# Half units of seven accumulating products in every slot, and two of four lower parts on GpSimd

**Trace summary.** One profiled execution on the slowest core, in us unless ns is written; L12 is line 12 of the kernel. 1 busy time (PEld: TensorE's weight loads), 2 busy tenths in 40 slices (PEclk: granted clock), 3 DMA queues, 4 the chain that ended last, 5 costly groups with the idle time before them and its releaser, 6 DMA issues.

```text
span 2193.5 us, 32778 instructions
## 1 busy us (share of the span) xinstructions
PE 2031.6 (93%) x11862; PEld 1168.3 (53%) x11862; DVE 1684.8 (77%) x2850; ACT 1094.7 (50%) x1663; POOL 1106.4 (50%) x788
## 2 busy tenths in 40 slices
PE   6889899999989999899999999899998999989997
PEld 3534344455545555555555555555554555546665
DVE  7897878779788788778788787887878878864444
ACT  5866454454544454454543655445454545433332
POOL 2457740455555454555445464554555545454446
PEclk9999999999999999999999999999999999999999
DMA  8557346352462433734354433635246243363332
GB/s 327 212 193 238 116 151 168 144 190 96 139 164 93 166 117 99 179 122 130 115 135 136 159 109 119 147 125 181 88 133 169 92 157 110 98 163 123 118 101 78
DMA packets 267265, 312.58 MB, mean 143 GB/s; under 512 B 181344, under 2 KB 191712, under 8 KB 265312
## 3 DMA queue, kind: packets, MB, share of 16 engines
q1 hardware_dynamic: 267104, 310.48, 45.8%
HBM read 221.02 MB, written 47.19 MB: 122 GB/s over the span
## 4 chain that ended last, share of the span: by engine, by line
PE 44%; DVE 30%; issue 10%; ACT 7%; POOL 6%; DMA 2%; SPq 1%; DVEq 0%; POOLq 0%; ACTq 0%
PE PF L1109 9%; PE PF L1111 8%; PE PF L1110 8%; DVE H L2230 5%; PE PD L1196 4%; PE PD L1198 4%; PE PD L1197 4%; POOL ring L2584 3%; DVE st L1873 2%; DVE PF L2210 1%; DVE W2S L2224 1%; POOL ring L2508 1%; DVE W2S L2240 1%; DVE ring L2250 1%; ACT H L1588 1%
## 5 line engine op out<-in xcount | busy, mean ns | idle before, releaser
L1109 PE MATMUL PF<-XF,WS 128*128 128x512 f16 x1778 | 680.8, 383 | 52.2 <-ACT PF L1540 20.8
L1110 PE MATMUL PF<-XF,WS 128*128 128x512 f16 x1778 | 679.2, 382 | 0.0
L1111 PE MATMUL PF<-XF,WS 128*128 128x512 f16 x1778 | 678.9, 382 | 0.0
L2584 POOL TENSOR_TENSOR ring<-ring,W2S 128x512 f32<-128x512 f32 x288 | 443.9, 1561 | 245.0 <-DVE W2S L2240 193.4
L1196 PE MATMUL PD<-W2S,H 128*128 128x256 f16 x1512 | 413.4, 273 | 23.1 <-DVE W2S L2240 20.0
L1197 PE MATMUL PD<-W2S,H 128*128 128x256 f16 x1512 | 413.2, 273 | 0.0
L1198 PE MATMUL PD<-W2S,H 128*128 128x256 f16 x1512 | 413.2, 273 | 0.0
L1109 PEld LDWEIGHTS PF<-XF,WS 128*128 128x128 f16 x1778 | 174.4, 98 | 267.1 <-issue 52.0
L1111 PEld LDWEIGHTS PF<-XF,WS 128*128 128x128 f16 x1778 | 174.9, 98 | 212.7 <-issue 5.1
L1110 PEld LDWEIGHTS PF<-XF,WS 128*128 128x128 f16 x1778 | 175.1, 99 | 152.1 <-issue 9.1
L1540 ACT ACTIVATE PF<-PF 128x512 f32<-128x512 f32 x127 | 73.8, 581 | 339.7 <-DVE W2S L2224 169.2
(11 more groups left out here) (362 smaller groups left out, 3492.9 us busy)
## 6 DMA issues: line engine op xcount, KB each, us to landing
WS<-wscr SPq DMA_DIRECT2D x112, 896.0 KB, 4.9
W2S<-w2f SPq DMA_DIRECT2D x196, 256.0 KB, 2.7
ring<-x SPq DMA_DIRECT2D x56, 256.0 KB, 5.9
wscr<-WS SPq DMA_DIRECT2D x16, 896.0 KB, 4.3
out<-ring SPq DMA_DIRECT2D x56, 256.0 KB, 3.1
RAW<-w13t SPq DMA_DIRECT2D x16, 512.0 KB, 4.8
xraw<-xT SPq DMA_DIRECT2D x28, 256.0 KB, 5.2
XF<-w SPq DMA_DIRECT2D x13, 512.0 KB, 17.8
```

The source lines that it names most:

```text
L1109: pe.matmul(bank, wh, th, start=i < 2 and j == 0, stop=False, skip_group_check=True)
L1110: pe.matmul(bank, wh, tl, start=False, stop=False, skip_group_check=True)
L1111: m = pe.matmul(bank, wl, th, start=False, stop=j == 1, skip_group_check=True)
L2584: gp.tensor_tensor(r, r, t, ALU.add).then_inc(g_r, 1)
```

**Starting point.**

- time, median of 3 runs: 2196.06 us (2193.64 to 2197.73)
- profiled execution: its own time, its span: 2195.28 us, 2193.5 us
- TensorE (PE) busy: 2031.6 us, 93%
- VectorE (DVE) busy: 1684.8 us, 77%
- ScalarE (ACT) busy: 1094.7 us, 50%
- GpSimd (POOL) busy: 1106.4 us, 50%
- mean granted TensorE clock: 0.988

**Task.**

```python
x = x + attention(layernorm(x))            # x: 8 x 1024 x 512, latent 128, compressed 64
h = silu(ln(x) @ W1.T) * (ln(x) @ W3.T)    # hidden 2048
x = x + fwht(h) @ W2.T                     # fwht: normalised Walsh-Hadamard over the 2048
```

**Modification.** The seven products are put in the order P1, P6, P7, P4, P2, P5, P3. P6, P7 and P4 go on accumulating in the bank of P1, and P3 in that of P5, without a restart; the running sum is read out between them. Eight of 14 units are copied by ScalarE and added to one row block each by GpSimd (8 additions for each `q` in place of 12), six are added to the rows by VectorE, and nothing is added onto `TT` any longer. Each unit is cut into two halves of 6 matmuls, and every one of the 28 slots of four blocks has one half, where before 14 of the 28 slots had a whole unit. What was finished in a slot is taken in the next one. Lower parts 0 and 3 of the four are made on GpSimd instead of VectorE. Two more forms have a second place; the output DMAs, the waits and the loads of W2's forms follow the new order. The matmuls are the same in number and shape. The core of the diff:

```diff
 DOWN_AT = (1, 3, 4, 6)
 
 QF = 4
-UNITS = {0: (1, 3, 6), 1: (1, 3, 4, 6), 2: (1, 3, 6), 3: (1, 3, 4, 6)}
-UNIT0 = {0: 0, 1: 3, 2: 7, 3: 10}
-
-P1, P6, P2, P4, P7, P5, P3 = range(7)
-
-HFORM = ("A11", "S2", "A12", "A22", "S3", "S1", "S4")
-PLACE_A = {"A11": (0, 0), "S3": (1, 8), "S1": (3, 2), "S2": (4, 4), "A12": (5, 5), "A22": (6, 6), "S4": (7, 16)}
+
+P1, P6, P7, P4, P2, P5, P3 = range(7)
+
+COPIED = (0, 1, 2, 3, 4, 5, 10, 11)
+ADDED = (6, 7, 8, 9, 12, 13)
+
+HFORM = ("A11", "S2", "S3", "A22", "A12", "S1", "S4")
+PLACE_A = {"A11": (0, 0), "S3": (1, 8), "S1": (2, 3), "S2": (4, 4), "A12": (5, 6), "A22": (7, 7), "S4": (16, 17)}
 PLACE_B = {"A11": 9, "S3": 10, "S1": 11, "S2": 12, "A12": 13, "A22": 14, "S4": 15}
 
 SPLITS = (("A11", "S3"), ("S1", "S2"), ("A12", "A22"), ("S4",))
 SPLIT_OF = {f: i for i, fs in enumerate(SPLITS) for f in fs}
 
-WFILE = (4, 0, 5, 2, 1, 3, 6)
+WFILE = (4, 0, 1, 2, 5, 3, 6)
...
-def unit_at(k, j):
+def half_at(k, j):
 
     q = k // 4 - 1
-    if q < QF or j not in UNITS[k % 4]:
-        return None
-    return q, UNIT0[k % 4] + UNITS[k % 4].index(j)
+    return None if q < QF or q >= NK // 4 - 1 else (q, 7 * (k % 4) + j)
+
+
+def done_at(k, j):
+
+    v = half_at(k, j - 1) if j else half_at(k - 1, 6)
+    return (v[0], v[1] // 2) if v and v[1] % 2 else None
...
-def tcopy_no(q, u):
-
-    return 4 * (q - QF) + {0: 0, 1: 1, 10: 2, 11: 3}[u] + 1
-
-
-def tadd_no(q, u):
-
-    return 4 * (q - QF) + {2: 0, 3: 1, 8: 2, 9: 3}[u] + 1
-
-
-def radd_no(q, u):
-
-    return 6 * (q - QF) + {4: 0, 5: 1, 6: 2, 7: 3, 12: 4, 13: 5}[u] + 1
-
-
-def grow_no(q, i, g):
-
-    return 12 * (q - QF) + (0, 2, 4, 8)[i] + (1, 1, 2, 2)[i] * (g + 1)
-
-
-def split_no(p, i):
+def copy_no(q, u):
+
+    return 8 * (q - QF) + COPIED.index(u) + 1
+
+
+def add_no(q, u):
+
+    return 6 * (q - QF) + ADDED.index(u) + 1
+
+
+def high_no(p, i):
 
     return 16 + 4 * (p - 2 * QF) + i + 1
+
+
+def low_no(p, i):
+
+    return 2 * (p - 2 * QF) + {0: 1, 3: 2, 1: 17, 2: 18}[i]
...
-        HX = w2s[:, 7168:8192].rearrange("p (m c) -> p m c", m=2)
+        HX = ((sc[:, :].bitcast(F16), wide[:, 0:256].bitcast(F16)), (w2s[:, 7168:7680], w2s[:, 7680:8192]))
...
+        def low_done(p, i):
+
+            return (v_lo, low_no(p, i)) if i in (1, 2) else (g_lo, low_no(p, i))
+
         def emptied(q, u):
 
-            return ((a_T, tcopy_no), (v_T, tadd_no), (v_r, radd_no), (v_r, radd_no), (v_T, tadd_no), (a_T, tcopy_no), (v_r, radd_no))[u // 2]
+            return (a_T, copy_no(q, u)) if u in COPIED else (v_r, add_no(q, u))
...
-            def unit(q, u):
+            def unit(q, u, tp):
 
                 i, g, n = u // 2, u % 2, form_no(q, u // 2)
-                bank = PD[:, u % 2, :]
-                w.wait_ge(v_lo, split_no(2 * q + 1, SPLIT_OF[HFORM[i]]))
-                w.wait_ge(d_wf[n % 3], 16 * (n // 3 + 1))
-                if u >= 2:
-                    sem, no = emptied(q, u - 2)
-                    w.wait_ge(sem, no(q, u - 2))
-                elif q == QF:
-                    w.wait_ge(v_ev, d_no(QF - 1, 6 + u))
-                else:
-                    sem, no = emptied(q - 1, u + 12)
-                    w.wait_ge(sem, no(q - 1, u + 12))
-                for tp in range(2):
-                    for r in range(2):
-                        th, tl = (part_of(q, r, HFORM[i], m)[:, (2 * g + tp) * 128:(2 * g + tp + 1) * 128] for m in range(2))
-                        wh, wl = (WR[n % 3][:, r, m, :] for m in range(2))
-                        o = bank[:, tp * 256:(tp + 1) * 256]
-                        pe.matmul(o, th, wh, start=tp == 0 and r == 0, stop=False, skip_group_check=True)
-                        pe.matmul(o, th, wl, start=False, stop=False, skip_group_check=True)
-                        m = pe.matmul(o, tl, wh, start=False, stop=r == 1, skip_group_check=True)
-                m.then_inc(p_u, 1)
+                if tp == 0:
+                    w.wait_ge(*low_done(2 * q + 1, SPLIT_OF[HFORM[i]]))
+                    w.wait_ge(d_wf[n % 3], 16 * (n // 3 + 1))
+                    if u >= 2:
+                        w.wait_ge(*emptied(q, u - 2))
+                    elif q == QF:
+                        w.wait_ge(v_ev, d_no(QF - 1, 6 + u))
+                    else:
+                        w.wait_ge(*emptied(q - 1, u + 12))
+                o = PD[:, g, tp * 256:(tp + 1) * 256]
+                for r in range(2):
+                    th, tl = (part_of(q, r, HFORM[i], m)[:, (2 * g + tp) * 128:(2 * g + tp + 1) * 128] for m in range(2))
+                    wh, wl = (WR[n % 3][:, r, m, :] for m in range(2))
+                    pe.matmul(o, th, wh, start=i in (P1, P2, P5) and tp == 0 and r == 0, stop=False, skip_group_check=True)
+                    pe.matmul(o, th, wl, start=False, stop=False, skip_group_check=True)
+                    m = pe.matmul(o, tl, wh, start=False, stop=r == 1, skip_group_check=True)
+                if tp:
+                    m.then_inc(p_u, 1)
...
-                    if unit_at(k, i):
-                        unit(*unit_at(k, i))
+                    if half_at(k, i):
+                        q, v = half_at(k, i)
+                        unit(q, v // 2, v % 2)
                     f = 7 * h + i
                     if s + 1 < NS:
                         for c, slot in slots(s, f):
@@ -1326,8 +1331,8 @@
                         sums()
                     if s == 0 and f in SPLIT_AT:
                         hadamard2(SPLIT_AT[f])
-            for u in range(14):
-                unit(NK // 4 - 1, u)
+            for v in range(28):
+                unit(NK // 4 - 1, v // 2, v % 2)
...
             def take(q, u):
 
+                n = copy_no(q, u)
                 w.wait_ge(p_u, unit_no(q, u))
-                if u >= 10:
-                    w.wait_ge(g_r, grow_no(q, 2, u % 2))
-                elif q > QF:
-                    w.wait_ge(g_r, grow_no(q - 1, 3, u % 2))
+                if n > 2:
+                    w.wait_ge(g_r, n - 2)
                 ac.activation(TT[:, u % 2, :], PD[:, u % 2, :], ACT.Copy, scale=afs[:, 65:66]).then_inc(a_T, 1)
 
             def take_at(k, j):
 
-                if unit_at(k, j) and unit_at(k, j)[1] in (0, 1, 10, 11):
-                    take(*unit_at(k, j))
+                if done_at(k, j) and done_at(k, j)[1] in COPIED:
+                    take(*done_at(k, j))
...
             def parts_low(p, i):
-                w.wait_ge(a_hi, split_no(p, i))
-                w.wait_ge(g_S, sum_no(p, (0, 2, 2, 3)[i]))
+                w.wait_ge(a_hi, high_no(p, i))
+                w.wait_ge(g_S, sum_no(p, 2))
                 ve.tensor_tensor(parts_at(p, i, 1), parts_from(p, i), parts_at(p, i, 0), ALU.subtract).then_inc(v_lo, 1)
 
             def add_unit(q, u):
 
                 i, g = u // 2, u % 2
-                b, t = PD[:, g, :], TT[:, g, :]
+                r = out_part(q, i == P4, i == P3, g)
                 w.wait_ge(p_u, unit_no(q, u))
-                if i in (P6, P7):
-                    w.wait_ge(g_r, grow_no(q, 0 if i == P6 else 1, g))
-                    w.wait_ge(a_T, tcopy_no(q, g))
-                    ve.scalar_tensor_tensor(t, b, afs[:, 65:66], t, ALU.mult, ALU.add).then_inc(v_T, 1)
-                else:
-
-                    r = out_part(q, i in (P4,), 1 if i == P3 else 0, g)
-                    if i == P2:
-                        w.wait_ge(g_r, grow_no(q, 0, g))
-                    elif i == P3:
-                        w.wait_ge(g_r, grow_no(q, 3, g))
-                    elif q > QF:
-                        w.wait_ge(g_r, grow_no(q - 1, 2, g))
-                    ve.scalar_tensor_tensor(r, b.rearrange("p (t c) -> p t c", t=2), afs[:, 65:66], r, ALU.mult,
-                                            ALU.add).then_inc(v_r, 1)
+                if i != P4:
+                    w.wait_ge(g_r, copy_no(q, g if i == P2 else 2 + g))
+                ve.scalar_tensor_tensor(r, PD[:, g, :].rearrange("p (t c) -> p t c", t=2), afs[:, 65:66], r, ALU.mult,
+                                        ALU.add).then_inc(v_r, 1)
 
             def add_at(k, j):
 
-                if unit_at(k, j) and unit_at(k, j)[1] not in (0, 1, 10, 11):
-                    add_unit(*unit_at(k, j))
+                if done_at(k, j) and done_at(k, j)[1] in ADDED:
+                    add_unit(*done_at(k, j))
...
-            def row_add(q, i, g):
-
-                t = TT[:, g, :].rearrange("p (t c) -> p t c", t=2)
-                w.wait_ge(*((a_T, tcopy_no(q, g)), (v_T, tadd_no(q, 2 + g)), (v_T, tadd_no(q, 8 + g)), (a_T, tcopy_no(q, 10 + g)))[i])
-                if q % 4 == 0 and i < 3:
+            def parts_low(p, i):
+                w.wait_ge(a_hi, high_no(p, i))
+                w.wait_ge(g_S, sum_no(p, i))
+                gp.tensor_tensor(parts_at(p, i, 1), parts_from(p, i), parts_at(p, i, 0), ALU.subtract).then_inc(g_lo, 1)
+
+            def row_add(q, u):
+
+                i, g = u // 2, u % 2
```

(154 more changed lines are left out.)

**Forecast.** TensorE, 93% busy, was taken to bound the kernel, so only its idle time could move. The terms -18 - 17 - 4 + 10 - 3 gave -32, or 2164 us; the prediction was 2166 us, range 2148 to 2188 us.

**Effect.** Change in run time: -2.4%.

The changed kernel took 2143.66 us in the median of four runs (2142.2 to 2147.54), the kernel before 2196.3 us beside it: 52.6 us less, a ratio of 0.9764 with a 95% interval of 0.9748 to 0.9781. The profiled execution took 2144.14 us and has a span of 2142.1 us.

What follows compares the result with a forecast made beforehand.

Steps and rivals of the forecast that it cites:

- The end: At the kernel's end, four fewer row additions on GpSimd ahead of the last two additions: some 3 us sooner.
- The rival: GpSimd's wide lower parts make the SiLU 0.3 us late in each of 110 blocks: 2205 us; slower side's chance 0.08.
- the price of a lighter VectorE: In attention and the normalisations, a VectorE with less work answers TensorE's waits a little earlier: -4 us.
- new waits of 10 us: ScalarE's in-order copies and lower parts on GpSimd, which gate the next SiLU, give back some: +10 us.
- the clock of the matmuls: On TensorE, the change leaves the matmuls' clock as it is, so only idle time can move.
- the waits of units would vanish: In units after 480 us, TensorE's 19.5 us of waits for additions onto TT nearly vanish: about -18 us.
- half of the waits of products would go: In projections, half units in every slot halve the 17.7 and 16.4 us waits for sums and copies in PF: -17 us.
- The forecast of 250 us for the moved lower parts: On GpSimd, the lower parts it gains take perhaps 250 us, estimated from its row additions.

**Why the prediction was wrong.**

The prediction named the right bound and the right side: TensorE is the busiest engine, none of its matmuls changed, and its lost time could fall, which it did. It gave 2166 us with a range of 2148 to 2188 us; the time is 2143.66 us, 52.6 us below the kernel before where 30 were forecast, and 4.3 us outside the range. The end came 3.8 us sooner, near the 3 us forecast: 1.8 us between the last product and the last matmul, and 5.9 us from that one's start to the end of the span where there were 7.8. The rival, that lower parts on GpSimd would hold up the SiLU, did not happen: in the changed kernel's trace no SiLU waits for them, and one single wait of TensorE, of 4.3 us at its weight load, is put down to them. Its price of 2205 us does not come out of its own numbers: 0.3 us in each of 110 blocks are 33 us, which on 2164 us give 2197 us, and on the 2196 us of the kernel before 2229 us.

**The step that failed first** is the price of a lighter VectorE. The prediction called its additions and lower parts off the path, gave their removal 4 us, and counted the lower parts on GpSimd among new waits of 10 us. With nothing changed but two of the four lower parts moved to GpSimd, the kernel took 24.6 us less (2173.5 beside 2198.1 us). The reason is a wait that the prediction read wrongly: it put TensorE's 19.5 us of waits for additions onto TT down to row additions on GpSimd. VectorE works its queue in order, and 11 of these 12 waits, 18.2 us, stood directly behind a lower part at which VectorE had waited 2.1 or 2.95 us until ScalarE's high part was there; at 1146.66 us GpSimd had even been idle for 4.64 us, until that same addition onto TT. With the lower parts moved alone, the additions onto TT and all row additions kept, these waits are gone, and the loss ahead of units falls by about 20 us.

**The second** is that the clock of the matmuls stays as it is. The kernel before had, after its first block, eleven stretches of a few us at a granted clock of 0.50, 1.2 GHz, ten in its course and one at its end; the changed kernel has three. That is about 14 of the 52.6 us, a term that the prediction put at nothing without a reason. Each of the ten began within 1.6 us of the end of a wait of 0.9 to 3.1 us, but with the half units alone only three of ten did, so why the clock fell less often in the changed kernel stays open.

**The third** is that the waits of units would vanish, 18 us less, and that half of the waits of products would go, 17 us, because of the even cover. With the accumulation alone the loss ahead of units did fall from 29.0 to 6.7 us. In the changed kernel it is 47.1 us, since half units wait for ScalarE's copies and VectorE's additions (21.4 and 10.6 us); with whole units in their old slots it is 7.8 us, so it is the halves that bring these waits, and the 10 us set aside for new ones were too little. Against that, products lost 34.1 us less, also because their waits had been read from a view that does not show short stops, and attention and norms 24.3 us less where 4 were forecast. A lighter VectorE does not explain the 24: with it and whole units, attention loses about as much as before. In all the halves are worth 11.8 us on top of the other parts and 7.7 us alone, less than the 17 forecast for them.

**The main cause of the outcome** is that TensorE's long waits for VectorE's queue ended: from 480 us on, 11 waits of 2 us or more, 29.9 us together, became none. To this come the 14 us of the clock. The largest part is the accumulation, in which P6, P7 and P4 go on in the bank of P1 and P3 in that of P5, with its new sharing of additions: alone, with whole units and all lower parts on VectorE, it gave 33 us (2163.5 us). Two chains that it ends are shown. One is the waits for additions onto TT, told above. In the other GpSimd's row additions held up an addition on VectorE, behind it `hidden`, and behind that ScalarE's copy in `PF`; TensorE's waits for such copies fell from 16.4 to 1.7 us with the accumulation alone and stayed at 14.7 us with the lower parts moved alone. The loss ahead of products fell by no more than 7.4 us with it, as TensorE then waited 12.0 us for one of VectorE's sums where it had waited 1.0 us. Since either part ends the first chain, their gains overlap: 33 and 24.6 us alone, 41.5 us together (2155.4 us), and 52.6 us with the halves. In the changed kernel the lower parts are worth 4.4 us, not clear of the noise.

How long VectorE stands is not the cause in itself. With the lower parts given back to it in the changed kernel it stood 154.7 us at them, more than the 143.5 us of the kernel before, and the time was 2148.05 us. Its stops for GpSimd fell from 35 to 9 us with the halves alone, for 7.7 us of gain, and rose to 55 us with the lower parts moved alone, for 24.6 us. Of the accumulation's 33 us, 24 remained when VectorE and ScalarE got back as many instructions as before, by four copies on VectorE (0.9892 against 0.9852), so most of it is not the amount of their work. How the 24 divide between the 112 fewer row additions on GpSimd and the new order in which units are taken from their banks stays open, as every run without additions onto TT has both. So does how much of the fall ahead of attention is only TensorE waiting at units instead.

**What to carry to other kernels.**

An instruction on an in-order queue costs its busy time and, where something urgent stands behind it, the time for which it waits there for its inputs. Follow a wait of the busiest engine back through that queue, past the instruction that ended it, before naming its cause. The total of such stops is not a price: 154.7 us of them cost next to nothing once nothing urgent stood behind. Give an instruction with late inputs to a queue that nothing urgent follows. Parts that end the same wait do not add up. Compare the granted clock of both traces before putting a gain down to waits alone. Spreading work evenly over slots of a busy engine is not free: it gave products and attention 48 us and lost 39 us at its own waits.

**What the runs showed of the hardware.**

VectorE and GpSimd took turns. A subtraction of 128x1024 on VectorE with both inputs in SBUF took 1.21 us at 1120.58 us in the changed kernel, while GpSimd was idle. The like one at 1136.59 us, beside GpSimd's form sums, is shown at 2.29 us:

```profile
1120.58 1.21 DVE L2208 TENSOR_TENSOR XS<-XS 128x1024 f32<-128x1024 f32 x1
```

```profile
1135.61 2.18 POOL L2554 TENSOR_TENSOR SH<-W2S,SH 128x512 f32<-128x512 f32 x1 [0.27 <-DVE W2S L2234]
1137.87 2.13 POOL L2554 TENSOR_TENSOR SH<-SH 128x512 f32<-128x512 f32 x1
```

GpSimd's sums take 1.26 us where VectorE is idle (at 2100.65 us). Here VectorE's instruction before that one runs from 1135.45 to 1136.66 us; the sum that starts at 1135.61 us ends at 1137.79 us, some 1.1 us behind it; VectorE's at 1136.59 us ends at 1138.88 us, 1.1 us behind that; and the second sum at 1140.00 us, 1.1 us behind again. The times fit one instruction running after the other, each shown from its start with its wait in it. So does the rest of the trace: from 480 us on, the 117 such instructions of VectorE that began beside an idle GpSimd took 1.20 to 1.23 us, and the 56 that began while GpSimd had one at work 1.65 to 2.32 us. The Trainium skill, "SBUF — State Buffer", section "Who interferes with whom", says that a VectorE instruction with two SBUF inputs contends with a GpSimd instruction that reads SBUF. The Trainium skill, "SBUF — State Buffer", section "Summary: rules for kernel authors", says that in this case the second one to issue fully blocks until the first finishes. The trace agrees with both, by these numbers. The mean row addition on GpSimd fell from 1.57 to 1.34 us as VectorE's work went down. The forecast of 250 us for the moved lower parts, made from the slow mean, was too high: they took 184 us.

The granted clock differed between kernels. After the first block the three kernels without the accumulation had 10 or 11 stretches at 1.2 GHz, which added 14 to 22 us to the distances between matmuls, and the five with it had 3 to 8, which added 3 to 12 us. A wait of TensorE of 0.9 us or more had ended within 1.6 us of the start of ten of the eleven in the kernel before, but only of three of the ten with the half units alone. Each count is from one execution.
